# A two-layer graph network on one core: where the next block's transposes and gathered sums stand among the four products of a block

### What is the reference?

```python
h = jnp.maximum(_layernorm(x, axis=-1), 0.0)
# second layer, with self loops:
deg = jax.ops.segment_sum(jnp.ones_like(dst), dst, num_segments=N)
dinv = jnp.where(deg > 0, jax.lax.rsqrt(deg), 0.0)
norm = dinv[src] * dinv[dst]
msg = (h @ W_gcn)[src] * norm[:, None]
agg = jax.ops.segment_sum(msg, dst, num_segments=N) + b_gcn
x = x + agg @ W_dense + b_dense
```

### What was edited?

On TensorE, the product of group 1 is moved ahead of `aggregate1` of the next block. The orders of ScalarE, VectorE, GpSimd and SyncE stay as they are.

```diff
                     def body1(b, turn, i, left):
                         pe.wait_ge(u_ready, KC * (b + 1))
                         multiply(b, i, 0)
+                        multiply(b, i, 1)
                         if left > 1:
                             aggregate1(b + 1, turn, i + 1)
-                        for j in range(1, J):
+                        for j in range(2, J):
                             multiply(b, i, j)
```

### What did one profiled run look like?

One profiled execution on the slowest core, in us unless ns is written; L12 is line 12 of the kernel. 1 busy time (PEld: TensorE's weight loads), 2 busy tenths in 40 slices (PEclk: granted clock), 3 DMA queues, 4 the chain that ended last, 5 costly groups with the idle time before them and its releaser, 6 DMA issues.

```text
span 2054.1 us, 27758 instructions
## 1 busy us (share of the span) xinstructions
PE 1996.4 (97%) x8960; PEld 1615.8 (79%) x8960; DVE 1198.6 (58%) x2472; ACT 881.7 (43%) x1485; POOL 354.3 (17%) x386
## 2 busy tenths in 40 slices
PE   5899999999999999999999999999999995999999
PEld 3688888888888888888888888888888884888887
DVE  5675555555555555556555555565555535778885
ACT  3444353453443534534434345344343434565553
POOL 1011101011011010110110101101101005556552
PEclk8899999999999999999999999999999997999999
DMA  8002202102022022020120220202202106365553
GB/s 268 7 16 60 67 6 66 51 21 66 15 56 67 6 68 57 15 66 19 50 68 7 67 60 12 67 22 47 68 8 67 47 19 153 111 173 168 162 166 119
DMA packets 47136, 136.57 MB, mean 66 GB/s; under 512 B 8742, under 2 KB 8758, under 8 KB 39447
## 3 DMA queue, kind: packets, MB, share of 16 engines
q1 hardware_dynamic: 37436, 115.35, 20.1%
q0 software_dynamic: 9600, 20.59, 3.6%
q10 hardware_dynamic: 42, 0.02, 0.0%
HBM read 104.76 MB, written 42.17 MB: 72 GB/s over the span
## 4 chain that ended last, share of the span: by engine, by line
PE 93%; issue 3%; DMA 2%; DVE 1%; ACT 1%; POOL 0%; SPq 0%; POOLq 0%; ACTq 0%; DVEq 0%
PE out_bank L268 18%; PE out_bank L269 18%; PE out_bank L270 18%; PE hid_bank L268 11%; PE hid_bank L270 10%; PE hid_bank L269 10%; PE sum_bank L1110 3%; PE sum_bank L1101 2%; PE hid_bank L1242 1%; PE sum_bank L1242 1%; PE sum_bank L1235 1%; PE hid_bank L1235 1%; DMA dense_whole<-in_L_gnn_W_dense 1%; DMA res<-mid 0%; DMA rows_x<-in_x,index 0%
## 5 line engine op out<-in xcount | busy, mean ns | idle before, releaser
L268 PE MATMUL hid_bank<-g_hi,w_hi 128*128 128x500 f32 x960 | 377.7, 393 | 0.0
L268 PE MATMUL out_bank<-w_hi,hid_hi 128*125 128x512 f32 x944 | 374.2, 396 | 3.0 <-DVE deg L892 3.0
L270 PE MATMUL hid_bank<-g_hi,w_lo 128*128 128x500 f32 x960 | 374.8, 390 | 0.0
L269 PE MATMUL out_bank<-w_lo,hid_hi 128*125 128x512 f32 x944 | 374.1, 396 | 0.0
L269 PE MATMUL hid_bank<-g_lo,w_hi 128*128 128x500 f32 x960 | 373.8, 389 | 0.0
L270 PE MATMUL out_bank<-w_hi,hid_lo 128*125 128x512 f32 x944 | 372.1, 394 | 0.0
L843 DVE TENSOR_TENSOR hid_lo<-hid_bank,hid_hi 128x500 fp32r<-128x500 f32 x236 | 160.1, 678 | 351.8 <-ACT hid_hi L679 351.8
L669 ACT ACTIVATE g_hi<-sum_bank 128x500 fp32r<-128x500 f32 x240 | 140.6, 589 | 318.4 <-DVE sum_bank L832 318.4
L268 PE MATMUL out_bank<-ws_hi,g_hi 128*125 128x512 f32 x640 | 254.1, 397 | 6.9 <-DVE g_lo L946 5.4
L675 ACT ACTIVATE hid_bank<-hid_bank,b_col 128x500 f32<-128x500 f32 x240 | 155.6, 649 | 242.7 <-PE hid_bank L270 242.7
L270 PE MATMUL out_bank<-ws_hi,g_lo 128*125 128x512 f32 x640 | 253.8, 397 | 0.0
(11 more groups left out here) (196 smaller groups left out, 2423.8 us busy)
## 6 DMA issues: line engine op xcount, KB each, us to landing
res<-mid SPq DMA_DIRECT2D x20, 903.0 KB
h<-in_x SPq DMA_DIRECT2D x20, 896.0 KB
res<-in_x SPq DMA_DIRECT2D x20, 896.0 KB
mid<-res SPq DMA_DIRECT2D x19, 903.0 KB
out<-res SPq DMA_DIRECT2D x19, 896.0 KB
w_whole<-in_L_gnn_W SPq DMA_DIRECT2D x6, 1024.0 KB, 14.7
res<-mid SPq DMA_DIRECT2D x20, 104.8 KB
h<-in_x SPq DMA_DIRECT2D x20, 104.0 KB
```

The lines of the kernel that those rows point to most:

```text
L268: pe.matmul(bank, s_hi, m_hi, start=start, stop=False)
L269: pe.matmul(bank, s_hi, m_lo, start=False, stop=False)
L270: return pe.matmul(bank, s_lo, m_hi, start=False, stop=stop)
```

### What were the times without the change?

| | before |
|---|---|
| time, median of 3 runs | 2054.42 us (2052.61 to 2054.71) |
| the profiled execution | 2055.61 us |
| its span | 2054.1 us |
| PE (TensorE) busy | 1996.4 us, 97% |
| DVE (VectorE) busy | 1198.6 us, 58% |
| ACT (ScalarE) busy | 881.7 us, 43% |
| POOL (GpSimd) busy | 354.3 us, 17% |
| PE's waits from 1743 us to the end | none listed |

### Faster or slower?

Change in run time: +6.6%.

| | before | after |
|---|---|---|
| median | 2054.42 us | 2189.15 us (2186.52 to 2190.82, 5 runs) |
| ratio | 1 | 1.0656, 95% interval 1.0640 to 1.0671 |
| span of the profiled execution | 2054.1 us | 2186.1 us |
| PE's waits for `res` (the evacuations) | none | 91.9 us in 18 waits |
| one steady block of the second layer | 15.55 us | 23.20 us |

What follows compares the result with a forecast made beforehand. TensorE was taken to bound the second layer; 2054.4 + 97 (stalls) + 14 (low clock) = 2165 us, less a few us for weaker blocks at the ends, gave 2162 us, between 2146 and 2182.

Steps and rivals of the forecast that it cites:

- where the time would be lost: Second layer: group 1's bank is free about 13.7 us after the sums end, but wanted after 8.3 us, so TensorE idles.
- the size of the stall: Second layer, 18 of the 20 blocks: TensorE idle about 5.4 us in each, 97 us in all.
- the term for the clock: Product behind the stall, second layer: low clock in half the blocks, 9 x 1.5 = 14 us.
- weaker blocks at the ends: Blocks at the ends of the second layer: a few us taken off the sum of 2165 us, giving 2162 us.
- VectorE's stretch: VectorE, second layer: 12.91 us from the sums' end to group 1's evacuation, taken to hang on the sums' end.

### Why was the prediction right in direction and wrong in size?

**The main cause.** The product of group 1 now comes three products (8.4 us) after the end of the sums, but VectorE evacuates its bank only behind its splits, 12.9 us after them. So TensorE stood still in 18 blocks, which cost about 100 us, and its clock fell each time, which cost another 35 to 38 us. With that one evacuation moved ahead of the splits, and TensorE's new order kept, the kernel took 2053.89 us against 2053.72 us before (ratio 1.0001). That removes all of the 134.7 us, the clock's part too.

**Right: where the time would be lost.** The forecast read VectorE's order as the limit: the evacuation of group 1 begins 12.91 us after the end of the sums, the bank is wanted after 3 x 2.78 = 8.3 us. After the change it was 12.88 us in a steady block, and PE waited in exactly 18 blocks.

**Right: the size of the stall.** It was put at 5.4 us in a block and 97 us in all. The trace lists 91.9 us of idle time. With 18 useless products in each stall, which kept the clock up in 17 of the 18 blocks, a block took 21.08 us instead of 15.55: a delay of 5.53 us, 100 us in all.

**Wrong: the term for the clock.** The forecast said that a gap of 5.4 us may let the clock fall in some blocks, took half of them, and put a slow product at 1.5 us more: 14 us. Both factors were too small. In all 18 blocks the product behind the wait ran at the low clock, wholly or in part; behind the shortest wait, 4.21 us, the clock fell while its first matmul ran. And this product took 5.28 us in ten of the blocks and 4.17 to 5.03 us in the other eight, on average 4.97 us, 2.1 us more than the 2.89 us that it took behind a wait at full clock. Measured against the kernel with useless products (2158.16 us, of which 4.2 us are products that filled no stall) the clock cost 35 us by the times and 38 us by the periods. That is 21 to 24 us above the forecast's term, nearly all of the 2189 - 2165 = 24 us by which its sum fell short. The further cut to 2162 us for "weaker blocks at the ends" was not borne out either: the last wait was shorter (4.21 us), but another was longer (6.71 us).

The size came from a row that did not stand for the case: the first product of the layer took 4.32 us before, but its clock came back on the way (its first matmuls were 0.43 us apart, its last 0.23 us). In ten of the 18 blocks of the changed kernel the clock came back only behind the product, so all twelve matmuls ran slow: 12 x (0.43 - 0.23) = 2.4 us. The Trainium skill tells of a kernel in which each tile's work starts cold behind a wait (TensorE: Matmul & The Clock Gate, section "HAM oscillation — how this bites in real kernels"). The trace agrees: the granted clock in the stall went from 1.00 to 0.50, and over 17 blocks it was 0.87.

**Left out: what makes VectorE's stretch so long.** The forecast took 12.91 us as it was. That was enough for the size of the stall, but it hides a second way out. One split of 64x512 takes 0.69 us alone and 4.67 us while GpSimd adds the bias. With the adds cut to 4 of 512 columns (the other columns go without the bias) no split took over 0.73 us, PE's waits fell from 91.9 to 27.2 us, the clock stayed up, and the kernel took 2086.34 us.

### What carries over to other kernels?

When work on one engine is moved, read the other engines' order against it. A bank is free when its evacuation comes up in the evacuating engine's queue, not when that engine has time; the slack is the time between that place and the moment when the bank is wanted again. Here the bank was wanted 15.5 us after the sums and free after 13.7 us, a slack of 1.8 us; the move brought the first number down to 8.3 us. The move had nothing to win here either, as TensorE never waited in these blocks: with both orders changed the kernel took 2053.89 us against 2053.72 us. If a move opens a repeating stall of some microseconds on TensorE, add the low clock behind every stall. A row whose matmuls all ran slow gives the upper bound, here 18 x (5.28 - 2.78) = 45 us; 35 to 38 us were measured, as the clock came back within the product in eight of the blocks.

### What did the runs show of the hardware?

- TensorE's clock fell in 17 stalls of 4.9 to 6.7 us, and right behind an 18th of 4.2 us. The windows before and behind the start of the product after that one:

```profile
2156.05:2156.55 0.50, 0.00 (x0) 0.00 (x0) 0.50 (x2) 0.00 (x0) 0.00 (x0) 1.00 0.00 0
2156.55:2157.05 0.50, 0.50 (x2) 0.42 (x3) 0.50 (x1) 0.00 (x0) 0.00 (x0) 0.79 0.00 0
```

  With stalls of at most 1.6 us (the kernel with the short bias add) it stayed at 1.00. With 18 matmuls in each stall it stayed at 1.00 where 0.2 to 1.2 us of idle time were left, and fell to 0.50 in the one block where 2.6 us were left.
- A VectorE operation can be held through several GpSimd operations in a row. In the changed kernel four adds of GpSimd lasted from 1916.87 to 1921.87, and the split that started at 1917.75 ended at 1922.42, not between two adds:

```profile
1916.87 5.00 POOL L620 TENSOR_TENSOR res<-res,bias_sb 125x512 f32<-125x512 f32 x4
```

The Trainium skill says that a VectorE operation with two inputs in SBUF and a GpSimd operation that reads SBUF exclude each other (SBUF — State Buffer, section "SBUF: two separate sides"). The trace agrees: 4.67 us instead of 0.69 us, and 0.69 us again with the short add. In the row above the hold did not end with the add that the split met but went on through the later ones.
